# A graph network's adjacency stage: where the target one-hots and the factor 4096 are made

### Which function is being tuned?

```python
XW = jnp.einsum('nf,rfo->rno', X, W)
msg = XW[etype, src] * A[:, None]                  # edge_weight
Y = jax.ops.segment_sum(msg, dst, num_segments=N)  # layer 0
x = _layernorm(x + Y)
# layers 1 and 3 sum x[src] over the edges of a dst: the same sum
# as (matrix of edge counts, 3125 x 3125) times x
```

### What does the change do?

VectorE makes `p3_ohd` with the factor 1 or 4096 in it, by a compare and a multiplication, and `p3_ohs` by one compare. `p3_ohw` is no longer made by VectorE: ScalarE scales `p3_ohd` by the weight, which has been divided by the factor once, ahead of the stage. For each slot ScalarE waits for `p3_ohd` and for the buffer; TensorE waits for `p3_ohw` ahead of the message matmul and for `p3_ohs` behind it.

```diff
--- before.py
+++ after.py
@@ -719,6 +719,16 @@
             chunks = act.value_load(nch_i[0:1, 0:1], min_val=NW, max_val=NCH)
             with act.Fori(0, chunks) as c_:
                 at = act.value_load(chunk_raw[0:1, ds(c_, 1)], min_val=0, max_val=RAW)
+                b0 = act.value_load(chunk_i[0:1, ds(c_, 1)], min_val=0, max_val=NB)
+                b1 = act.value_load(chunk_i[0:1, ds(c_ + 1, 1)], min_val=1, max_val=NB)
+                with act.Fori(b0, b1) as b:
+                    for k in range(U):
+                        i = b * U + k
+                        act.wait_ge(S("ohd3"), i + 1)
+                        act.wait_ge(S("msg3_free"), i + 1)
+                        hold(act)
+                        nc.scalar.activation(p3_ohw[k], p3_ohd[k], ACT.Copy, scale=w_t[:, ds(i, 1)]
+                                             ).then_inc(S("ohw3"), 1)
                 act.wait_ge(S("win3"), c_ + 1)
                 act.wait_ge(S("unp3"), c_ * 2 + 2)
                 hold(act)
@@ -1037,6 +1047,8 @@
             L(V.scalar_tensor_tensor(out=key_w, in0=fld_t, scalar=float(-HALF), in1=src_ps,
                                      op0=ALU.mult, op1=ALU.add))
             L(V.tensor_scalar(key_w, key_t, float(-CENTRE), None, ALU.add))
+            L(V.tensor_scalar(p1_x, fld_t, 1.0 / FIELD - 1.0, 1.0, ALU.mult, ALU.add))
+            V.tensor_tensor(w_t[:, :], w_t[:, :], p1_x, ALU.mult)
             V.tensor_scalar(fld_w, fld_t, float(FIELD - 1), 1.0, ALU.mult, ALU.add
                             ).then_inc(S("tab_out"), 1)
             barrier(dve, 1)
@@ -1052,9 +1064,9 @@
                 for k in range(U):
                     i = b * U + k
                     dve.wait_ge(S("slot3_free"), i + 1)
-                    V.tensor_scalar(p3_ohd[k], p3_iota128, rel_t[:, ds(i, 1)], None, ALU.is_equal)
-                    V.tensor_scalar(p3_ohw[k], p3_iota128, rel_t[:, ds(i, 1)], w_t[:, ds(i, 1)], ALU.is_equal, ALU.mult)
-                    V.tensor_scalar(p3_ohs[k], p3_iota, key_t[:, ds(i, 1)], fld_t[:, ds(i, 1)], ALU.is_equal, ALU.mult
+                    V.tensor_scalar(p3_ohd[k], p3_iota128, rel_t[:, ds(i, 1)], fld_t[:, ds(i, 1)], ALU.is_equal, ALU.mult
+                                    ).then_inc(S("ohd3"), 1)
+                    V.tensor_scalar(p3_ohs[k], p3_iota, key_t[:, ds(i, 1)], None, ALU.is_equal
                                     ).then_inc(S("ohs3"), 1)
 
             def unpack(made):
@@ -1519,10 +1531,11 @@
                 b1 = pe.value_load(chunk_i[0:1, ds(c_ + 1, 1)], min_val=1, max_val=NB)
                 with pe.Fori(b0, b1) as b:
                     for k in range(U):
-                        pe.wait_ge(S("ohs3"), b * U + (k + 1))
+                        pe.wait_ge(S("ohw3"), b * U + (k + 1))
                         pe.wait_ge(S(f"g_x{k}"), b * 16 + 16)
                         mm(ps[:, 3, 0:D], p3_ohw[k], p3_msg[k], start=False, stop=False, skip_group_check=True
                            ).then_inc(S("msg3_free"), 1)
+                        pe.wait_ge(S("ohs3"), b * U + (k + 1))
                         for g in range(3):
                             mm(ps[:, g, :], p3_ohd[k], p3_ohs[k][:, g * 512:(g + 1) * 512],
                                start=False, stop=False, skip_group_check=True)
```

### Where does the old version spend its time?

The page is one execution under the profiler, slowest core; times in us unless marked ns, Lnnn a source line. Parts: engine busy times, 40 slices in busy tenths (PEclk is TensorE's granted clock), DMA queues, the critical chain, the costliest instruction groups (busy, mean ns, idle before and its releaser), DMA issues. The chain is left out here.

```text
span 5208.2 us, 104324 instructions
## 1 busy us (share of the span) xinstructions
PE 4205.7 (81%) x28626; PEld 3431.8 (66%) x28627; DVE 4017.8 (77%) x8139; ACT 1317.8 (25%) x2668; POOL 2886.3 (55%) x2801
## 2 busy tenths in 40 slices
PE   0877777777775785999999999999999961777767
PEld 0344334344443785999999999999999960556532
DVE  5588888888777564999999999999999966776631
ACT  0100000000001332444444444444444420000000
POOL 2477777777773003777777777777777730000000
PEclk9789889989888897999999999999999985988778
DMA  1111222211224443333332222222222231443335
GB/s 36 63 58 57 69 69 69 70 57 57 69 68 47 161 154 90 79 83 81 81 83 80 83 79 83 79 83 81 81 83 80 83 93 50 123 117 109 97 123 191
DMA packets 307278, 442.46 MB, mean 85 GB/s; under 512 B 68653, under 2 KB 198893, under 8 KB 295710
## 3 DMA queue, kind: packets, MB, share of 16 engines
q1 hardware_dynamic: 227998, 333.96, 19.7%
q0 software_dynamic: 79232, 107.90, 9.8%
HBM read 311.35 MB, written 130.28 MB: 85 GB/s over the span
## 5 line engine op out<-in xcount | busy, mean ns | idle before, releaser
L1455 PE MATMUL ps<-area 128*128 128x512 bf16 (+5 forms) x8635 | 1623.2, 332 | 491.9 <-DMA area<-d_xw,area 237.8
L1455 PEld LDWEIGHTS ps<-area 128*128 128x128 f32 (+1 forms) x8635 | 1027.4, 173 | 1085.6 <-issue 316.7
L657 POOL DMA_INDIRECT area<-d_xw,area x880 | 1072.6, 1219 | 332.4 <-issue 218.7
L686 POOL DMA_INDIRECT area<-d_q,area x784 | 880.5, 1123 | 224.2 <-issue 209.3
L1455 PE MATMUL ps<-c_a,xh 128*128 128x256 f32 x3920 | 971.0, 283 | 0.0
L677 POOL DMA_INDIRECT area<-d_x,area x784 | 801.8, 1023 | 241.8 <-issue 226.5
L1459 PE MATMUL ps<-ident,area 128*128 128x128 f32 (+1 forms) x4681 | 680.6, 276 | 232.7 <-DVE area L1029 54.7
L773 ACT ACTIVATE xh<-ps 128x640 fp32r<-128x640 f32 x784 | 553.3, 706 | 1157.8 <-PE ps L1459 1148.2
L1455 PE MATMUL ps<-c_b,xh 128*128 128x256 f32 x3136 | 783.6, 282 | 0.0
L1455 PEld LDWEIGHTS ps<-c_a,xh 128*128 128x128 f32 x3920 | 746.4, 190 | 0.0
L1459 PEld LDWEIGHTS ps<-ident,area 128*128 128x128 f32 (+1 forms) x4681 | 552.0, 144 | 239.7 <-DVE area L1029 54.9
(11 more groups left out here) (322 smaller groups left out, 4769.4 us busy)
## 6 DMA issues: line engine op xcount, KB each, us to landing
area<-d_adj SPq DMA_DIRECT2D x50, 1562.5 KB, 6.4
d_adj<-area SPq DMA_DIRECT2D x39, 1562.5 KB
area<-d_v SPq DMA_DIRECT2D x220, 256.0 KB, 2.6
d_v<-area SPq DMA_DIRECT2D x197, 256.0 KB
area<-in_edge_attr SPq DMA_DIRECT2D x392, 128.0 KB
area<-d_xw,area POOLq DMA_INDIRECT x880
area<-d_x,area POOLq DMA_INDIRECT x784
area<-d_q,area POOLq DMA_INDIRECT x784, 3.0
```

The lines of the kernel that those rows point to most:

```text
L657: pool.indirect_dma_start(out=p3_msg[k % U], out_offset=None, in_=d_xw, in_offset=bass.IndirectOffsetOnAxis(ap=p3_idx[r][:, k:k + 1], axis ...
L686: pool.indirect_dma_start(out=p8_qg[j], out_offset=None, in_=d_q, in_offset=bass.IndirectOffsetOnAxis(ap=p8_qidx[r][:, j:j + 1], axis=0)). ...
L1455: return nc.tensor.matmul(out, lhsT, rhs, start=start, stop=stop, **kw)
```

### What were the times without the change?

| what | value |
|---|---|
| time, median of 3 (range) | 5216.93 us (5215.31 to 5238.66) |
| profiled execution: its time; its span | 5209.97 us; 5208.2 us |
| busy over the whole span: TensorE, VectorE, ScalarE, GpSimd | 81%, 77%, 25%, 55% |
| mean granted TensorE clock | 0.908 of full |
| 400 to 600 us (inside the stage): TensorE, VectorE, ScalarE, GpSimd busy | 148.40, 161.26, 10.73, 154.36 of 200 us |
| 400 to 600 us: granted TensorE clock | 0.89 |

### Did it help?

About level: a run takes 0.43% less time than it did.

| | median us (range), runs | ratio of the runs, 95% interval |
|---|---|---|
| before | 5216.18 (5206.37 to 5238.66), 20 | |
| changed | 5197.14 (5181.25 to 5218.04), 20 | 0.9957 [0.9946, 0.9968] |

The kernel became 0.43% faster, about 20 us. The profiled execution of the changed kernel took 5192.83 us (span 5191.1 us).

The account below looks back on a forecast made before the run. GpSimd's gathers bound mid-chunk and VectorE the chunk ends: 0.5 plus 0.3 us over 39 chunks, about 31 us, perhaps some microseconds more from gathers, against about 2 us of setup. Forecast 5183 us, range 5125 to 5230.

Parts of the forecast that it names:

- shorter chains at the chunk ends: Chunk ends, where VectorE sets the pace: 0.8 us for each of 39 chunks, about 31 us.
- some microseconds more: GpSimd's gathers, 1219 ns on average against 0.99 us in the calm stretch: shorter VectorE bursts may shorten them.
- faster by over 0.5%: Whole kernel: chance 0.52, against 0.33 for within 0.5% and 0.15 for slower by over 0.5%.
- In the middle of a chunk GpSimd sets the pace: Mid-chunk: gather 0.99 us plus 0.30 us issue, about 1.3 us a slot; VectorE idles, so a shorter one-hot saves nothing.
- 0.5 us come off VectorE's chain: Chunk end: removing L1056 saves 0.25 us twice, ahead of VectorE's unpacking of the chunk before and behind it.
- 0.3 us off the message matmul: Chunk end: TensorE's message matmul may run before the source one-hot is there, some 0.3 us.
- The new instructions keep their durations: VectorE's one-hots: the compare with one operation and the 128-column one with two were expected to take as long as before.
- ScalarE's scaling fits into 0.52 us: ScalarE, each slot: scaling takes under the 0.52 us of its 512-column copies, well inside 1.3 us a slot.
- the feared 39 us: Chunk ends: ScalarE's loop bounds and scaling after emptying PSUM delay TensorE's first matmul 1 us a chunk, giving 5255 us.
- The setup gains about 2 us: Setup: two added instructions on the weights lengthen it by about 2 us.

### Why was the prediction right, and for the wrong reason?

The forecast was a gain of 34 us, to 5183 us, from shorter chains at the chunk ends (39 chunks of 0.8 us), with "some microseconds more" from gathers that are held up less. Measured were 5197 us, a gain of about 20 us inside the range. The direction held, by luck in part: of the two terms the large one was nothing, and the small one was the cause. The range, 5125 to 5230 us, took in the 5216 us of the kernel before as well, and the outcome, faster by 0.43%, was the one that had been given 0.33 and not the 0.52 of "faster by over 0.5%".

**The main cause.** VectorE's shorter work on a slot lets GpSimd's gathers through. With the removed 128-column instruction put back into the changed kernel the time was 0.9988 [0.9975, 1.0001] of the kernel before and the gathers took 1223 ns in the mean again, instead of 1153 ns. With that instruction left out of the kernel before and nothing put in its place, the time was 0.9891 [0.9863, 0.9920] and the gathers took 1134 ns (not all of this is the shorter slot, as told below). In all kernels that were run, the stage's gathers are busy 1073 to 1089 us where VectorE has its third instruction and 997 to 1029 us where it has not.

How a shorter VectorE does that is read from the timelines. Most gathers that start while the source one-hot (1,563 columns) runs go on only when that has ended. Some 0.8 us after that they need VectorE out of the way a second time. Where VectorE works without a pause, its slots lay 1.02 us apart before, with the next source one-hot running from 0.34 to 1.02 us after the end of the first. So the second time fell into it: of the 260 gathers that started in a source one-hot and met no unpacking, 158 ended over 1.05 us after that one-hot, 0.13 us (median) after the end of the next. After the change the slots lie 0.76 us apart: the next one-hot has just ended, the median gather ends 0.81 us after the first, and only 18 of 358 end over 1.05 us after it. With the removed instruction put back into the changed kernel it was 158 of 271 again. The put-back instruction exchanged for one of another kind and the same length left the gathers at 1221 ns, which fits a cause in the spacing and not in the kind. The traces agree: before the change the gathers that started in the two integer instructions of the unpacking ended 0.12 us after them (median of 35). That the gathers carry the gain, and not VectorE in another way, is argued from these times; a kernel whose gathers do not go through GpSimd was not tried. The gain does not need a higher clock of TensorE: with the factor put back and ScalarE's scaling kept, the stage took 1426.4 us at a granted clock of 0.89, against 1449.7 us at 0.89 before.

**How the sum closes.** Over a shortest gather of 0.94 us, the gathers that met no unpacking lost 147 us before and 97 us after; those that met it 98 and 90 us; and the gaps between gathers grew from 372 to 408 us, since GpSimd, now faster, waits more for TensorE (101.2 to 174.7 us of its idle time). Together that is -50 - 8 + 36 = -22 us, the 22.3 us by which the stage got shorter.

Point by point:

- *In the middle of a chunk GpSimd sets the pace, and a shorter one-hot saves nothing there.* Right: in the calm part of chunks a gather started every 1.4 us in both kernels (1.38 us before and 1.42 us after over nine slots of each of 32 chunks, a difference that hangs on which nine are taken).
- *At a chunk's end 0.5 us come off VectorE's chain and 0.3 us off the message matmul, 0.8 us in 39 chunks, 31 us.* This step failed: it took a wait that ended last at the chunk's end for one that sets the stage's length. From the first copy out of PSUM to the next chunk's first message matmul it took 3.91 us before and 3.87 us after (medians). VectorE's first source one-hot was indeed ready sooner, at 3.44 instead of 3.77 us, but TensorE did not start sooner. And where it did, nothing came of it: with the order of TensorE's waits alone changed it started at 3.66 us, and the time was 1.0000 [0.9984, 1.0016] of the kernel before; with TensorE's loop bounds read earlier in the changed kernel it started at 3.68 us, and the ratio stayed at 0.9964. TensorE's first matmul being released by VectorE, as its row said, did not make that wait worth anything. With the order of waits changed alone the gathers behind it were no shorter (1089.3 us of busy time in the stage, against 1072.6 us before), so the earlier start was lost again there.
- *Gathers are longer where VectorE runs without a pause; shorter bursts may give some microseconds more.* The mechanism was right and its size far too small: 58.1 us of busy time, of which some two thirds (40.2 us more idle time in front of the gathers) were given back as waiting.
- *The new instructions keep their durations.* The 128-column one-hot with two operations took 330 ns (262 ns with one), the 1,563-column one with one took 638 ns (692 ns with two); the sum held within 14 ns, and the slots came closer by the 0.26 us that were forecast as 0.25 us.
- *ScalarE's scaling fits into 0.52 us and may come late at a chunk's end.* It took 401 ns. At a chunk's end it began 2.83 us after the first copy at the earliest, and the feared 39 us did not come: with its product taken out of TensorE's way the ratio was 0.9958 [0.9942, 0.9974], the changed kernel's own.
- *The setup gains about 2 us.* The stage began 4.1 us later than before, at 188.2 us; but among kernels without the two instructions it began between 184.1 and 187.7 us, so their price can't be told from that spread.

**What the change did not get.** With the removed instruction left out and nothing in its place the kernel gained 1.1%, with the change 0.43%. Neither part of the change explains the difference by itself: with ScalarE's scaling alone the ratio was 0.9953, with the factor's move alone 0.9968, with both 0.9957, and with neither 0.9891. The traces show where most of it lies. In the two kernels with neither, VectorE paused 0.33 us between the shift and the first 1.84 us instruction of the unpacking (never less than 0.32 us in the 39 chunks); in the kernel before, the changed one and all others that were run it paused 0.22 or 0.23 us in 36 to 38 of the 39 chunks. A gather that the shift had held ends 0.12 us after it, and the next starts 0.30 us later. With the pause of 0.22 us it starts 0.20 us into the 1.84 us instruction, is held, and takes 2.46 us. With the pause of 0.33 us it starts 0.09 us into it and takes 0.94 us: so it went in 20 chunks of the kernel with real one-hots in the buffers that the removed instruction had written, and in 21 of the one with zeros there. One of them, in the former (the row with x2 is the pair of 1.84 us instructions; 0.33 is the pause):

```profile
477.20 3.66 DVE L1077 SCALAR_TENSOR_TENSOR area<-area,chunk_keep 128x1563 f32<-128x1563 f32 x2 [0.33 <-DVE area L1071]
477.30 0.94 POOL L657 DMA_INDIRECT area<-d_xw,area  x1 [0.30 <-PE ps L1456]
```

Counted over the stage, the gathers that met the unpacking lost 72 us in the kernel with real one-hots, against 90 us in the changed kernel, 97 us with the factor's move alone and 100 us with the scaling alone (98 us before): 18 to 29 us of the 28 to 34 us by which its stage was shorter than theirs. So the 1.1% is not the worth of a shorter slot alone, and neither the scaling nor the move need cost anything by itself.

**What stays open.** Why VectorE pauses longer in those two kernels, no run shows; none changed the pause by itself. What is left of the difference, up to 11 us, lies in shorter gaps between gathers, and goes with a granted clock of TensorE that was a little higher there.
```profile
184.10:1633.80 1449.70, 1091.37 (x5475) 579.66 (x5475) 1169.71 (x2831) 67.96 (x190) 1107.03 (x990) 0.89 0.22 61
188.20:1615.60 1427.40, 1080.05 (x5475) 571.84 (x5475) 965.82 (x1951) 419.82 (x1071) 1045.17 (x990) 0.90 0.23 62
187.70:1586.50 1398.80, 1050.24 (x5436) 566.50 (x5475) 964.33 (x1955) 67.95 (x190) 1035.03 (x990) 0.91 0.25 63
184.20:1610.60 1426.40, 1083.78 (x5475) 574.10 (x5475) 960.76 (x1951) 419.64 (x1071) 1062.24 (x990) 0.89 0.23 62
```

Whether the clock is a cause or a consequence of the shorter stage is not shown.

### What carries over to other kernels?

Where GpSimd issues gathers beside a busy VectorE, price an instruction taken from VectorE by the gathers that it holds up, not by its place in a chain of waits: here 347 ns less on VectorE shortened a gather by 66 ns in the mean, and what the longer waits for TensorE left of that was the gain. A wait that ends last at a stage's seam is worth something only if what comes behind it is ready sooner too; moving the first matmul by 0.25 us at each of 39 seams moved the time by nothing. And when the removal alone gains more than the change (here 1.1% against 0.43%), look in its trace for what else has moved before blaming the replacement: here a pause of VectorE that was 0.11 us longer let one more gather through at about half of the chunk ends.

### What did the runs show of the hardware?

- A gather's release is sharp. Started inside the 1.84 us instruction with two inputs from SBUF (L1076, before the change), 37 of 38 gathers ended 0.81 to 0.83 us after it. Started inside a source one-hot with the next one over in time, they ended 0.81 us after (median after the change); met by an instruction at their end, 0.12 to 0.13 us after.
- Whether a gather is held turned on some 5 ns of its start: in all kernels that were run, those that started up to 0.094 us into the first of the two 1.84 us instructions took 0.94 us (42 gathers), and those that started between 0.098 and 0.216 us into it 2.45 to 2.57 us (247 gathers).
- So an instruction's spacing can matter more than its length: gathers that started in a source one-hot ended over 1.05 us after it in 158 of 260 cases where VectorE's next one lay 1.02 us on, and in 18 of 358 where it lay 0.76 us on.
- A 128-column compare with a second operation and a second scalar per partition took 68 ns more than with one (330 against 262 ns); on 1,563 columns the second operation cost 54 ns (692 against 638 ns): about the same price on twelve times the columns.
